# Another order table for the items of a two-layer transformer kernel

## The diff under test

The string that orders all items is replaced by another. Each kind of item keeps its own sequence and its count (2572 letters before and after); only the interleaving of the kinds differs. The functions that read the table and all instructions are untouched. Counts of neighbours in the string, before and after: `u` behind `u` 417 and 472, `r` behind `u` 305 and 346, `u` behind `r` 448 and 314, `r` behind `r` 27 and 44, `v` behind `u` 298 and 180, `v` behind `r` 36 and 111, `v` behind `v` 25 and 49. In the last lines, the two turns of sorted rows are the `x` on either side of the last `O` before; after, they are two `x` ahead of the last `c`.

```diff
--- before.py
+++ after.py
 LINES = (
-    "xxxxxxxxxxxxxxxxxxxxxxxxxxxxwwwxxxxxxxxxxxrxxxxxxxrrrrrrrrrrrrrrrrrrrHrrr",
-    "uuuruxxuruuruvuuxvuvruruxuvcruuxruruvuruxruuxrvuruuruvuruxHxuurrvuurxruuvruuw",
-    "urvuvrxuruuvcruxOxuruuvruuxrxuruvuvxxuruurvcxuuruvxruuruxxxxxvuuvuuHuruvuuuuvuuuwvxvrvxcr",
-    "uuruxOuruxruuvrxuruuxruurvxuvuruxxruurvcxxruurvuruuruvuruxxHuuvxxruruuvuruuvrxuruuw",
...
-    "uvruvuruuruvcuruuruvOuxruuvvruuuvcxruruuvxruuruvurxuuvruruuuvruuruuuHvrurxuvvr",
-    "uuuruuvcrxxuuruvuuuOuuvuxvruruuvcuruuxvruruuvuxrxruuvruurxruuuvxuuvHxuuxxxu",
-    "uuvuvxxxuuxxxxvcuuuvuuOuuuvvuuvcuuuvuuuvuuuuvuuuuvuuuuvuuuvvvcxOxxxx",
+    "xxxxxxxxxxxxxxxxxxxxxxxxxxxxw",
+    "w",
+    "w",
+    "xxxxxxxxxxxrxxxxxxxrrrrrrrrrrrrrrrrrrrHrrruw",
+    "uruuruurxuuvuururvuuvuuvxururxxurcxruuvruuurvruuvururuuvuuxHxruurxuruvuurvuruvuururxuvuucrxxurur",
+    "vuruuvvuurxruurxvcxrxuuxOuxurxuxruuvuuxxuvuuvHuxuurvuuruvuuxxuvvuuvrrcuuxvuuw",
+    "rxxruurxuururuvuurvvcruuurvruuxvuurxrxuurvuururuuvuruOuuxHruxrxxxrruuvruxuw",
+    "vvuurvucurruuvuurvruuvuururvcuuruvuruurxvuururuuvruuuvHuurOuuurvw",
...
+    "uuruuvruuvHuuurrvuurvuuruvuruuvucruruuvrruuuvvvrcuuOuuruxvruuuw",
+    "rvururuxuxrxruuuxuuHvrrxuuuvuruxuruvuurvruuvruuuruvurcuxruuvuuxrvruuvxvcrurxuuvuururvuururuuvruu",
+    "uvHxuuruOuurvuxruuururxvuuvuuvurcuruuvuuuxruvuruxvuruvcuurxurvuruuvuruurxurxuuruxvHvuuvxuuuxvxvu",
+    "uuvuOcxuuuOuuxvuuuxvvuuvuucuxuuuuuuvuuxuvuuvxuuuxvxuuvvvvxxcOxxx",
 )
```

More of the change, by code:

```diff
@@ L145 @@
 LINES = (
-    "xxxxxxxxxxxxxxxxxxxxxxxxxxxxwwwxxxxxxxxxxxrxxxxxxxrrrrrrrrrrrrrrrrrrrHrrr",
-    "uuuruxxuruuruvuuxvuvruruxuvcruuxruruvuruxruuxrvuruuruvuruxHxuurrvuurxruuvruuw",
-    "urvuvrxuruuvcruxOxuruuvruuxrxuruvuvxxuruurvcxuuruvxruuruxxxxxvuuvuuHuruvuuuuvuuuwvxvrvxcr",
-    "uuruxOuruxruuvrxuruuxruurvxuvuruxxruurvcxxruurvuruuruvuruxxHuuvxxruruuvuruuvrxuruuw",
-    "uruvuvxruruuvcxruuurvuOuruuvvruuuvcruruuvruruuvruuruvuruuuvHururuuvruuuwr",
-    "uruvuvruruuvcruuurvuOuruuvvruuxruvcruxruvruruuvuruuxxuuuHvuurvuuuruvxuruuwr",
@@ L152 @@
[L152 to L175, removed]
@@ new lines @@
+    "rxxruurxuururuvuurvvcruuurvruuxvuurxrxuurvuururuuvuruOuuxHruxrxxxrruuvruxuw",
+    "vvuurvucurruuvuurvruuvuururvcuuruvuruurxvuururuuvruuuvHuurOuuurvw",
+    "uurvruuvvrcuuurvuururuuvruuvuurvcuruurvurxuuxvruurvuxururuuuOuurxuvxHruurvruxruuvvruuurvuurucruu",
+    "w",
+    "uw",
+    "rvruuvuruvuruvruucuOuurvruuurruuuxuuuHvuuxvuururvurxuuvuurvuururxvuurvucurururuuvuurxuOxrvruuvru",
+    "xxruuvruuururuuucxuuuHxvuurvxvruuuvruurvuxurvvrw",
+    "uuuvcruruuvrruuuvvxuurxvcuurrxvruuvruuurxvuurruuxxruuvxHuuruOuurxxruuvruurxrw",
@@ new lines @@
+    "uuvuruuvxuururuvuucrxuruvuurvruuvvrcuuxruvuururuuxxruuvHuurxrvuuvuruvruruuvvrxuuvrcuxuurvruuOuur",
+    "vruuvvcurxuurvuuruxvuruuOxuurxruuxuuuw",
+    "Hvxuuw",
+    "vururuvvuuruvruvrcuuurvuruuruurvuxurvuruvrcuuurvruuxvruuw",
+    "OxuurxruuuruvruuvHuurruvuurxurvuurvuurvuururcuuurvuuxrvuruvvcruuuOruuvruuurvuuruuruuxuHuuvuuxurv",
+    "ruuuvuurvruxuvvcruuurvruuuruxuruuruvw",
+    "vuruvucxururxvruuurvruuxruuruuxw",
+    "OuuvHruurxurvruuuvvuururvuurxuuxruruuvurucxruurvruuvvuruuOuxurvruuxxruuurcxuurvvxHuruuvruuvruurv",
@@ new lines @@
+    "uruuvvuruuruvuruucrxxruxw",
+    "uxvuruurvxxxuuvruurvuurxxucrurw",
+    "uuvuurxuurvvHurruuvuurvvruuurvuruurxuvcuuOuuruvvuuuw",
+    "OuurvvcxruuurvruuxxvruurvuuruuruxuurvHuurruvuurxruuvruuvuurvucurruuvurvuurvuruuvcruuruxvuruurvuu",
+    "ruruuvuuruxHxuuvuuOruuvvuruuvuruvcruuuOuurvw",
+    "rw",
+    "uuxurvuruuurvvcruuurvxrxuuvuururvuurxurxruuvrxuurxxHuurrxxuurxvuuruvvuurvuurw",
+    "urucxruuvurruvuuvvcurruuvuxurxururuuvuurruxuvuruuvxHurxuOuuurvrxuuuxrvvuurvrcxuuuxxrvuurruvvurux",
+    "OuurxvrcuruuvuururuuruuvuruxHuxuuvururuvuuuvuuxrvuruuvuurvcw",
@@ new lines @@
+    "ruuururuuurvuurvruuxvvcruruxuvuurxruurxxruuuxuuHvxuurvuuruvuruuvuruuOuurvrxuvvrw",
+    "cuuruuruuvruuOuurvruuvvcruuurvruuvxrxuuruuruuvuruw",
+    "vHxxrruxuvruuuvvuurrxuurvuucruuruvuururvvuuvrrcuuxxxuurvruuruvuuxruruvuruvruuxxxHruuOurxuuvuurxr",
+    "uuvvuurw",
+    "ruuvxcrxuuxurvvuuruOuxurvvrcuruuxvuxruuvruurxxruuxuuuHvxuuruvuurxuvuururuuvruuw",
+    "uruvruuurvcruuurvruuuvOuw",
+    "xxruvuruuvruurxxrcxuurxruuxuuuHvxruurvvuuvruuurvvxuruurvuurvcuurOxuururuvvrxuuurvuuruvcrxuruvuru",
+    "uruxruuxrrvruuvruxuHxuxw",
@@ new lines @@
+    "urxuurvvuuvvxuuxruruxuuvxucrruuuvuuvrxuruuvurxuuuvw",
+    "rucrxuxxuxuvuuOrvurxuurvruuuvHururuvxuruurxuvvruuruvcruuuOururuuvuurvxuruxxvvcuururvuurvuxururw",
+    "uuruuvruuvHuuurrvuurvuuruvuruuvucruruuvrruuuvvvrcuuOuuruxvruuuw",
+    "rvururuxuxrxruuuxuuHvrrxuuuvuruxuruvuurvruuvruuuruvurcuxruuvuuxrvruuvxvcrurxuuvuururvuururuuvruu",
+    "uvHxuuruOuurvuxruuururxvuuvuuvurcuruuvuuuxruvuruxvuruvcuurxurvuruuvuruurxurxuuruxvHvuuvxuuuxvxvu",
+    "uuvuOcxuuuOuuxvuuuxvvuuvuucuxuuuuuuvuuxuvuuvxuuuxvxuuvvvvxxcOxxx",
```

## What the kernel has to compute

```python
x = x + attn0(layernorm(x))        # causal softmax attention over 1024 tokens
x = x + ffn0(layernorm(x))         # real(ifft(fft(x) @ w)) + bias
x = x + attn1(layernorm(x))        # causal, projections shared by the heads
x = x + moe(layernorm(x))          # 8 experts of 256, the best 2 of each token
```

## The kernel as it stood

| | |
|---|---|
| median of three runs | 1080.44 us |
| profiled execution, span | 1080.8 us |
| TensorE matmul busy | 1012.5 us (94%) |
| VectorE busy | 883.4 us (82%) |
| ScalarE busy | 764.9 us (71%) |
| GpSimd busy | 530.1 us (49%) |
| share of TensorE in the chain that ended last | 73% |

### Its profile

One profiled execution on the slowest core, in us unless ns is written; L12 is line 12 of the kernel. 1 busy time (PEld: TensorE's weight loads), 2 busy tenths in 40 slices (PEclk: granted clock), 3 DMA queues, 4 the chain that ended last, 5 costly groups with the idle time before them and its releaser, 6 DMA issues.

```text
span 1080.8 us, 26511 instructions
## 1 busy us (share of the span) xinstructions
PE 1012.5 (94%) x9529; PEld 481.8 (45%) x9529; DVE 883.4 (82%) x1367; ACT 764.9 (71%) x1435; POOL 530.1 (49%) x858
## 2 busy tenths in 40 slices
PE   4679899999999999999999999999989999899997
PEld 2324343434344444443444444444333433389876
DVE  7689888989888989889989888899989887264465
ACT  3128787777787878877778787787877778766621
POOL 3414453252653635635365367553476365360772
PEclk9659999989999999999999999999999999899999
DMA  4421242110232112211113111211111102256422
GB/s 122 131 74 32 79 139 64 32 29 27 88 110 62 35 58 66 64 57 32 31 31 89 32 32 31 90 31 32 38 41 54 38 31 56 77 157 177 125 70 81
DMA packets 62036, 71.43 MB, mean 66 GB/s; under 512 B 11760, under 2 KB 40432, under 8 KB 61808
## 3 DMA queue, kind: packets, MB, share of 16 engines
q1 hardware_dynamic: 57968, 62.69, 19.9%
q0 software_dynamic: 3072, 6.30, 2.0%
q10 hardware_dynamic: 864, 0.74, 0.2%
HBM read 47.14 MB, written 26.21 MB: 68 GB/s over the span
## 4 chain that ended last, share of the span: by engine, by line
PE 73%; DVE 12%; ACT 5%; issue 3%; DMA 2%; POOL 2%; SPq 1%; ACTq 1%; DVEq 0%; POOLq 0%
PE psum L776 23%; PE psum L753 14%; PE psum L721 11%; DVE block_max L1416 8%; ACT probs L1056 4%; PE psum L718 4%; PE psum L796 3%; PE psum L949 3%; PE psum L940 3%; PE psum L739 2%; PE psum L987 2%; PE psum L1000 2%; PE psum L807 2%; PE psum L786 2%; DMA q_rows<-shift_t 1%
## 5 line engine op out<-in xcount | busy, mean ns | idle before, releaser
L1056 ACT ACTIVATE probs<-psum 128x512 f32<-128x512 f32 x1152 | 613.3, 605 | 186.5 <-PE psum L753 184.7
L1416 DVE TENSOR_REDUCE block_max<-psum 128x8 f32<-128x1024 f32 x576 | 674.4, 1219 | 67.4 <-PE psum L721 62.9
L776 PE MATMUL psum<-probs,vg 128*32 128x512 f32 (+3 forms) x3072 | 328.2, 506 | 10.0 <-POOL probs L1306 6.3
L753 PE MATMUL psum<-q_rows,k_rows 50*128 50x512 bf16 (+3 forms) x1536 | 322.6, 330 | 11.5 <-ACT probs L1056 6.5
L1306 POOL TENSOR_SCALAR_AFFINE_SELECT probs<-probs 128x512 f32<-128x512 f32 (+1 forms) x320 | 173.1, 547 | 212.6 <-ACT probs L1056 206.2
L721 PE MATMUL psum<-k_rows,q_rows 48*128 48x128 bf16 (+2 forms) x2560 | 264.9, 267 | 11.4 <-DVE block_max L1416 9.3
L721 PEld LDWEIGHTS psum<-k_rows,q_rows 48*128 48x128 bf16 x2560 | 118.4, 96 | 149.4 <-issue 57.2
L753 PEld LDWEIGHTS psum<-q_rows,k_rows 50*128 50x128 bf16 x1536 | 104.1, 95 | 180.5 <-ACT probs L1056 137.3
L776 PEld LDWEIGHTS psum<-probs,vg 128*32 128x32 f32 x3072 | 63.5, 109 | 112.3 <-issue 69.6
L1286 POOL CAST shift<-low 128x32 bf16<-128x32 f32 x32 | 6.7, 209 | 200.2 <-DVE low L1425 200.2
L718 PE MATMUL psum<-mask 64*128 64x512 bf16 (+1 forms) x512 | 75.9, 339 | 1.7 <-DVE block_max L1416 1.5
(11 more groups left out here) (183 smaller groups left out, 949.2 us busy)
## 6 DMA issues: line engine op xcount, KB each, us to landing
k_rows<-k_split SPq DMA_DIRECT2D x378, 32.0 KB
q_rows<-q_split SPq DMA_DIRECT2D x63, 96.0 KB
q_split<-parts SPq DMA_DIRECT2D x21, 256.0 KB
k_split<-parts SPq DMA_DIRECT2D x21, 256.0 KB
q_rows<-q_split SPq DMA_DIRECT2D x63, 64.0 KB
out_t<-in_L_ffn_w_in SPq DMA_DIRECT2D x26, 128.0 KB
x_sorted<-in_L_attn_x SPq DMA_DIRECT2D x2, 1280.0 KB, 6.0
q_rows<-x_sorted SPq DMA_DIRECT2D x5, 512.0 KB, 6.2
```

Of the source, the lines that this page charges most:

```text
L753: done = nc.tensor.matmul(m.psum[:, bank, col:col + w], m.k_rows[rows_of(e, True), buf, pair, kb * P:(kb + 1) * P], m.q_rows[rows_of(e, Tr ...
L776: done = nc.tensor.matmul(m.psum[32 * hh:32 * hh + 32, OUT_BANK, q0 % BANK:q0 % BANK + w], m.vg[:, n % 2, kb, hh, :], m.probs[:, (n * len( ...
L1056: nc.scalar.activation(out, m.psum[rows, UNIT_AT[number % UNIT_DEPTH], 0:columns], function, **more).then_inc(bank_read, 1)
L1416: nc.vector.tensor_reduce(out, blocks, axis=AX.X, op=ALU.max).then_inc(ring_read, 1)
```

## Forecast, written ahead of the run

The prediction took TensorE to bound the kernel where the order acts. From 1080.4 us it took 7 us for waits and 1 us for the turns of sorted rows, giving 1072.4; it predicted 1073 us, range 1060 to 1090 us.

## Measured

Run time went down by 4.2%.

The kernel with the new table took 1034.14 us (median of four runs, 1031.78 to 1036.28) against 1079.76 us for the old one: 45.6 us less, a ratio of 0.9583 with a 95% interval of 0.9567 to 0.9599. The prediction had the side right and the size wrong: 1073 us, in a range from 1060 to 1090 us.

The account below looks back on a forecast made before the run.

Parts of the forecast that it names:

- Only idle time can be won: TensorE, 80 to 950 us: the change adds and removes no work, so an order can remove only 28.5 us of idle time.
- a third of the named waits: TensorE's waits for VectorE's maxima (9.3 us), ScalarE's exponentials (6.5) and GpSimd's masks (6.3), together 22.1 us: about 7 us gone.
- Adjacency of units and scores fell from 1197 to 1176 places, so nothing is credited: Units or scores beside each other on TensorE: adjacency can hide drains, but such places become fewer, so 0 us credited.
- Units stand less often directly before a value product, so waits for ScalarE and GpSimd shrink: Score units directly before a value product, 180 times instead of 298: more slack against waits of 6.5 and 6.3 us.
- One microsecond from the earlier turns of sorted rows: At 900 to 950 us: both turns of sorted rows now stand before the last copy, expected to save 1 us.
- Score items directly behind score items could stop TensorE for 1.0 us each: Strongest way to slower: 17 added neighbours each stop TensorE for most of 1.0 us, about 1096 us; slower had chance 0.32.

## Review

### Why the forecast had the side right and the size wrong

**The main cause.** TensorE bounds the attention, and with the new order the same 9529 matmuls need less of its time. From first unit to first expert matmul 879.5 us became 829.5 us, of which 35.9 us are busy time and 14.1 us idle time; by place, about three quarters of it lies in stretches of units and scores (437.9 to 400.8 us). Units work on one half of the array's rows each, and a stretch of units and scores with an odd number of units leaves a half empty: 302 such stretches became 174, at 0.107 us each 13.7 us. Changes of the array's shape fell from 977 to 906, at 0.096 us each 6.8 us. Waits of single items, most of them hidden behind the other half's work, fell by about 16 us, and up to 8.5 us went with less time at 1.2 GHz. Together this is 45 of the 50 us by which the two profiled executions differ; about 5 us are not placed. The price of an odd stretch was tested by itself: 24 value products moved by one unit, where the trace showed slack, made 48 more odd stretches and added 4.3 us (5.1 us foretold; with no new waits behind the first unit, in a kernel with less work on ScalarE and VectorE). The price of a change of shape is read from the traces and was not tested by a run of its own; the shares of waits and clock are worked out from the traces and not shown.

**"Only idle time can be won": wrong, the step that failed.** The forecast took TensorE's busy time of 797.35 of 820 us as work that no order can change, which left 28.5 us of idle time to win, and a third of the named waits, 7 us, as likely. Busy time here means that some matmul is in the array. It holds changes of shape, times with one half empty and waits of one half while the other runs. The forecast's sum has no term for it; it fell by 36 us, more than twice the fall in idle time (14 us).

**"Adjacency of units and scores fell from 1197 to 1176 places, so nothing is credited": wrong count.** The forecast saw that two units take 0.39 us as one does and three 0.60 us, which is this effect. But it counted neighbours of any kind in the string. What counts is whether a stretch holds an even number of units, and the string's items x in which TensorE has no part do not end a stretch. Counted over TensorE's items, stretches fell from 467 to 432 and odd ones from 302 to 174.

**"Units stand less often directly before a value product, so waits for ScalarE and GpSimd shrink": right.** The idle time before these fell from 6.5 to 1.2 us and from 6.3 to 0.5 us, 11 us, or 9 us with the 1.9 us that the wait for VectorE's maxima grew, where 7 were forecast for all three kinds. By the count of waits per item, about as much again was won inside the busy time. So the side was right for its own reason, but waits carry only some 16 of the 50 us.

**"One microsecond from the earlier turns of sorted rows": wrong, it was nothing.** In the chain of waits, from the end of the last value product to the projection behind it 946.44 - 941.87 = 4.6 us passed before and 896.44 - 891.78 = 4.7 us after. Before:

```profile
939.04 2.83 PE psum L776 x24
...
946.44 2.05 PE psum L807 x16
```

After:

```profile
891.10 0.68 PE psum L788 x8
...
896.44 2.05 PE psum L819 x16
```

In the chain, the time between goes to ScalarE's copies, of the expert weights among them, and to the turn of the attention's rows, not to the turns of the sorted rows.

**"Score items directly behind score items could stop TensorE for 1.0 us each": present, but small.** These neighbours rose from 27 to 44 and the waits for VectorE's maxima from 17 to 23 times, 9.3 to 11.2 us.

**Is it that ScalarE and VectorE are fed better?** Only in part. With half the columns of each exponential and of each maximum left out, VectorE was busy for 58% and ScalarE for 52% of the span, and the new order was still 41.8 us faster (1042.3 and 1000.6 us). A gain that came from these engines' throughput would have shrunk. Waits for single banks and masks were part of it even so: by the count per item they fell from 30 to 12 us there.

**Do the three counts explain the order?** Not by themselves. The old order with 200 value products moved so that odd stretches, changes of shape and the distance of products from their units were the new order's took 1139.4 us, 60 us more than the old order, and units and scores waited longer for banks (by the count per item, units 39.5 to 98.5 us, scores 9.7 to 44.3 us). I take it that the counts are worth their price only if the spacing of units and scores is kept; no run shows the new order's spacing by itself.

### What to carry to other kernels

When an engine is 97% busy, ask what its busy time contains before taking the idle 3% as the limit of a new order: count, from the start times, how long the same instructions take in different company. Where matmuls use half of the array's rows, keep them in stretches with equal work on both halves, and do unlike shapes in groups. Move items only where the trace shows slack for what moves forward; 132 value products moved to make odd stretches even, and nothing else, cost 36 us.

### What the runs showed of the hardware that was not expected

- Two matmuls on different halves of the rows start 4 ns apart and stream side by side; a later unit can start before the last matmul of an earlier score (80.552 and 80.566 us in the trace before), so in these traces the halves behave as two queues.
- A change of the array's shape takes 0.094 to 0.098 us from the last column in to the next start, whichever of the three main shapes it is between, against 0.004 to 0.007 us where the shape stays.
- Moving 132 of the 384 value products by a few places, with every engine's work unchanged, cost 36 us on the old order, and moving 157 of them cost 66 us on the new one. Waits for banks grew in both, so where items share banks, their spacing can cost more than the 13.7 us of the array's own time that was at stake.
